# Attention scores on two 64-row groups of TensorE instead of one 128-row contraction of stacked halves, and weighted sums four tiles behind instead of three

## The diff under test

The parts of q and k stay where the splitting writes them: head 0 of a pair on partitions 0 to 63, head 1 on 64 to 127, high and low parts in tiles of their own, and a slot for each of the four pairs. The tile `nat`, the stacked tiles and the 128 copies are gone. The scores of a tile become eight matmuls of 64 rows (four products for each half of 512 keys); the second half of tile n and the first half of tile n+1, which belong to different heads and so to different row groups, are issued in turns. Scores go through a ring of five PSUM banks, two to a tile; every fifth tile has its banks at the two ends of the ring, and there row maximum and exponential are taken in two instructions each. `TP` and `OT` share a bank, and the group statistics move to the `AV` bank. The weighted sum runs four tiles behind, with five buffers of turned numerators and four of numerators ahead of the transpose; the readings of finished outputs move by a step.

```diff
...
-FIRST_PAIR_TURNED = 9
-
-STACK = [0, 1, 0, 2]
...
+SCORE_PRODUCTS = ((HI, HI), (LO, HI), (HI, LO), (LO, LO))
+SCORE_BANKS = 5
...
-LAG = 3
-NPT = 4
-NPHL = 3
+LAG = 4
+NPT = 5
+NPHL = 4
 ND = 6
...
+def banks_of(n):
+
+
+    return 2 * n % SCORE_BANKS, (2 * n + 1) % SCORE_BANKS
...
-        nat = sb("nat", [P, 2, 2, HALF], F16)
-
-        QK = sb("QK", [P, 3, 3, 2, T], F16)
-        QS, KH, KL = QK[:, 0], QK[:, 1], QK[:, 2]
+        QK = sb("QK", [P, PAIRS, 2, 2, T], F16)
...
-        SC = ctx.enter_context(nc.psum_tensor("SC", [P, 2, T], F32))
+        SC = ctx.enter_context(nc.psum_tensor("SC", [P, SCORE_BANKS, HALF], F32))
         AV = ctx.enter_context(nc.psum_tensor("AV", [P, HALF], F32))
-        TP = ctx.enter_context(nc.psum_tensor("TP", [P, 4, P], F32))
-        OT = ctx.enter_context(nc.psum_tensor("OT", [P, HALF], F32))
+        TO = ctx.enter_context(nc.psum_tensor("TO", [P, HALF], F32))
         FB = ctx.enter_context(nc.psum_tensor("FB", [P, HALF], F32))
         SUMS = AV[:, 0:4 * (D + 1)].rearrange("p (k d) -> p k d", d=D + 1)
-        wbank = SC[:].rearrange("p a (b m c) -> p (a b) m c", b=2, c=P)
-        HEAD_BANKS = [FB[:], OT[:]]
-        TAIL_BANKS = [SC[:, m // 2, (m % 2) * HALF:(m % 2 + 1) * HALF] for m in range(4)]
+        MEANS = AV[:, HALF - KC:HALF]
+        TP = TO[:, 0:(ST - ND) * P].rearrange("p (c t) -> p c t", t=P)
+        OT = TO[:, HALF - TG:HALF]
+        wbank = SC[:, 0:4, :].rearrange("p a (m c) -> p a m c", c=P)
+        HEAD_BANKS = [FB[:], TO[:]]
+        TAIL_BANKS = [SC[:, m, :] for m in range(4)]
...
                 self.eng.wait_ge(self.sem, self.n)
-        Q_STACKED, K_STACKED = 4 * 16, 4 * 16
-        PAIR_STACKED = Q_STACKED + K_STACKED
+        def qk_part(part, pair, n):
+
+
+            return QK[:, (pair + 3) % PAIRS, n // 2, part, (n % 2) * HALF:(n % 2 + 1) * HALF]
+
+        def scores_of(n):
+
+
+            h0, h1 = banks_of(n)
+            if h1 == h0 + 1:
+                return [(slice(0, T), SC[:, h0:h1 + 1, :].rearrange("p a s -> p (a s)"))]
+            return [(slice(0, HALF), SC[:, h0, :]), (slice(HALF, T), SC[:, h1, :])]
...
-            def stack_qk(F, b, pair, n):
-                kind, half = n // 2, n % 2
-                cols = slice(half * HALF, half * HALF + HALF)
-                buf = STACK[pair]
-
-                sp.wait_ge(filler_out, QKV_BEFORE[F] + 1)
-                wait(sp, s_done, b * STEPS + [-16, -32, 16, 0][pair])
-                for a in range(2):
-                    rows = slice(a * D, a * D + D)
-                    if kind == 0:
-                        for part in (HI, LO):
-                            sp.dma_start(QS[part * D:part * D + D, buf, a, cols], nat[rows, half, part, :]) \
-                                .then_inc(stacked[half], 16)
-                    else:
-
-                        for z in range(2):
-                            sp.dma_start(QK[z * D:z * D + D, 1:3, buf, a, cols], nat[rows, half, :, :]) \
-                                .then_inc(stacked[half], 16)
-
             for kc in range(KC):
...
-            sp.wait_ge(w_turned, FIRST_PAIR_TURNED)
-            for F, (kind, b, i0, i1) in enumerate(HEAD_FILLERS):
-                if F == NUMBER["qk", 0, 1, 0]:
-
-                    sp.wait_ge(w_turned, 12)
-                if kind == "qk":
-                    stack_qk(F, b, i0, i1)
             for k in range(SLOTS):
...
                 item = finished(n - 2)
-                if item and item[0] == "qk":
-                    stack_qk(NUMBER[item], *item[1:])
-                elif item and item[0] == "proj":
+                if item and item[0] == "proj":
                     store(item)
...
-                nc.tensor.matmul(OT[:, TG:TG + KC], gavg[:], sums[:, stage, :], start=True, stop=True) \
+                nc.tensor.matmul(MEANS, gavg[:], sums[:, stage, :], start=True, stop=True) \
                     .then_inc(stat_out, 1)
-            def scores(b, i):
+            def half_scores(n, half):
+
+                b, i = n // STEPS, n % STEPS
                 pair, t, a = tile_of(b, i)
-                if i % 4 == 0:
-
-                    for half in range(2):
-                        pe.wait_ge(stacked[half], (b * PAIRS + pair + 1) * PAIR_STACKED)
-
-                wait(pe, e_done, b * STEPS + i - 1)
-                for half in range(2):
-                    cols = slice(half * HALF, half * HALF + HALF)
-                    for K, start in ((KH, True), (KL, False)):
-                        last = nc.tensor.matmul(SC[:, i % 2, cols], QS[:, STACK[pair], a, t * P:(t + 1) * P],
-                                                K[:, STACK[pair], a, cols], start=start, stop=not start)
-                last.then_inc(s_done, 1)
+                rows = slice(a * D, a * D + D)
+                bank = banks_of(n)[half]
+                slot = (pair + 3) % PAIRS
+                for j, (pq, pk) in enumerate(SCORE_PRODUCTS):
+                    yield nc.tensor.matmul(SC[:, bank, :], QK[rows, slot, 0, pq, t * P:(t + 1) * P],
+                                           QK[rows, slot, 1, pk, half * HALF:(half + 1) * HALF],
+                                           start=(j == 0), stop=(j == 3))
+
+            def scores(n):
+
+
+                new = n + 1
+                if new < IMAGES * STEPS and new % 4 == 0:
+
+                    b, i = new // STEPS, new % STEPS
+                    pe.wait_ge(filler_out, QKV_BEFORE[NUMBER["qk", b, tile_of(b, i)[0], 3]] + 1)
+
+                wait(pe, e_done, n - 1)
+                second = half_scores(n, 1) if n >= 0 else [None] * 4
+                first = half_scores(new, 0) if new < IMAGES * STEPS else [None] * 4
+                for last, other in zip(second, first):
+                    pass
+                if n >= 0:
+                    (last if other is None else other).then_inc(s_done, 1)
             def transposes(n):
                 pe.wait_ge(e_done, n + 1)
                 wait(pe, tl_done, n)
+                wait(pe, at_read, (n - 5) // 4)
                 for c in range(ND, ST):
                     last = nc.tensor.transpose(TP[:, c - ND, :], Pr[:, n % 2, c * P:(c + 1) * P], id32[:])
                 last.then_inc(t_done, 1)
...
+                wait(pe, tl_done, min(4 * count + 8, IMAGES * STEPS))
...
             pe.wait_ge(w_lo, 16)
-            scores(0, 0)
+            scores(-1)
+            scores(0)
             for b in range(IMAGES):
                 for i in range(STEPS):
                     n = b * STEPS + i
-                    if i + 1 < STEPS:
-                        scores(b, i + 1)
-                    elif b == 0:
-                        scores(1, 0)
+                    if n + 1 < IMAGES * STEPS:
+                        scores(n + 1)
+                    if n % 4 == 1 and n >= 9:
+                        outputs_transposed(n // 4 - 2)
                     if n >= 1:
                         transposes(n - 1)
                     item, lo, hi = portion(b, i)
...
                                 pe.wait_ge(at_done, 16 if item[1] == 0 else 16 + 12)
                         filler(item, lo, hi)
+                    if b == 0 and i - 1 in (MEAN_STEP, VAR_STEP):
+
+                        pe.wait_ge(stat_read, 3 if i - 1 == MEAN_STEP else 4)
+                    if b == 0 and i in (MEAN_STEP, VAR_STEP):
+                        group_average(1, (i == VAR_STEP) * 1)
                     if n >= LAG:
                         weighted_sum(n - LAG)
-                    if n % 4 == 0 and n >= 8:
-                        if b == 0 and i - 1 in (MEAN_STEP, VAR_STEP):
-
-                            pe.wait_ge(stat_read, 3 if i - 1 == MEAN_STEP else 4)
-                        outputs_transposed(n // 4 - 2)
-                    if b == 0 and i in (MEAN_STEP, VAR_STEP):
-                        group_average(1, (i == VAR_STEP) * 1)
             last = IMAGES * STEPS
+            weighted_sum(last - 4)
             transposes(last - 1)
...
                 if n == 1:
                     act.wait_ge(filler_out, len(HEAD_FILLERS))
-                nc.scalar.activation(Pr[:, n % 2], SC[:, n % 2, :], ACT.Exp, bias=nbias[:, n % 4:n % 4 + 1],
-                                     scale=sscale[:, 0:1]).then_inc(e_done, 1)
+                for cols, banks in scores_of(n):
+                    ins = nc.scalar.activation(Pr[:, n % 2, cols], banks, ACT.Exp, bias=nbias[:, n % 4:n % 4 + 1],
+                                               scale=sscale[:, 0:1])
+                ins.then_inc(e_done, 1)
...
-                    hi = nat[:, half, HI, :]
-
-                    wait(act, stacked[half], (b * PAIRS + i0) * PAIR_STACKED + (Q_STACKED if i1 >= 2 else 0))
+                    hi = qk_part(HI, i0, i1)
+
+                    wait(act, s_done, b * 16 * (i0 + 1))
                 nc.scalar.activation(hi, y, ACT.Copy).then_inc(yh_done, 1)
...
                     n = b * STEPS + i
                     numerators(n)
```

(57 more changed lines are left out.)

## The program it belongs to

```python
# x: (16, 512, 32, 32) float32; 32 groups; 8 heads of 64 channels; t = 1024 positions
xn = group_norm(x) * gn_w + gn_b                      # (b, 512, 1024)
qkv = einsum('oc,bct->bot', qkv_w, xn) + qkv_b        # (b, 1536, 1024)
q, k, v = split(qkv.reshape(b * 8, 192, t), 3, axis=1)
scale = 1 / sqrt(sqrt(64))
weight = softmax(einsum('bct,bcs->bts', q * scale, k * scale), axis=-1)
a = einsum('bts,bcs->bct', weight, v)
out = xf + einsum('oc,bct->bot', proj_w, a.reshape(b, 512, t)) + proj_b
```

## The kernel as it stood

| | before |
|---|---|
| median of 3 runs | 529.43 us (527.01 to 564.17) |
| profiled execution | 535.02 us, slowest core's span 533.2 us (cores 520.9 to 533.2) |
| TensorE busy | 457.3 us, 86%, 4746 matmuls |
| VectorE, ScalarE, GpSimd busy | 66%, 71%, 65% |
| score matmuls (L502) | 512, 139.6 us, mean 398 ns |
| DMA transposes PTD<-PHL (L385) | 128, median 4.1 us from issue to landing |
| DMA copies QK<-nat (L399) | 64 of 128 KB and 64 of 64 KB, medians 2.8 and 2.0 us |
| main DMA queue | 80.24 MB, 80.8% of 16 engines' span |

### Profiler output for the unedited kernel

One profiled execution on the slowest core, in us unless ns is written; L12 is line 12 of the kernel. 1 busy time (PEld: TensorE's weight loads), 2 busy tenths in 40 slices (PEclk: granted clock), 3 DMA queues, 4 the chain that ended last, 5 costly groups with the idle time before them and its releaser, 6 DMA issues.

```text
span 533.2 us, 12370 instructions; the slowest of 8 cores (520.9 to 533.2 us)
## 1 busy us (share of the span) xinstructions
PE 457.3 (86%) x4746; PEld 275.1 (52%) x4746; DVE 350.8 (66%) x609; ACT 378.4 (71%) x570; POOL 346.7 (65%) x312
## 2 busy tenths in 40 slices
PE   0029969869999999999999899959989988898996
PEld 0023435326665566666665566526555655465552
DVE  1598826637678866777776677746767766576732
ACT  2646524569987988889987788848778776687730
POOL 1274444276679998687887687846767755667742
PEclk9987868868888888999999999979999999999999
DMA  8933002457988997999987999796998998999983
GB/s 211 239 101 119 2 0 69 123 118 142 166 162 141 177 150 158 186 166 135 157 146 156 180 143 155 159 188 95 168 183 160 169 184 173 183 164 215 198 206 132
DMA packets 225466, 81.04 MB, mean 152 GB/s; under 512 B 205696, under 2 KB 217984, under 8 KB 225408
## 3 DMA queue, kind: packets, MB, share of 16 engines
q1 hardware_dynamic: 223248, 80.24, 80.8%
q10 hardware_dynamic: 2160, 0.01, 0.3%
HBM read 13.12 MB, written 4.19 MB: 32 GB/s over the span
## 4 chain that ended last, share of the span: by engine, by line
PE 46%; DMA 26%; issue 7%; DVE 7%; POOL 4%; SPq 4%; ACT 2%; ACTq 1%; POOLq 0%; DVEq 0%
DMA PTD<-PHL 15%; PE FB L480 15%; PE SC L502 14%; PE AV L534 12%; DMA out_dram<-xres 5%; DMA bp<-in_L_conv_proj_b_dram 4%; PE TP L511 4%; SPq L399 1%; SPq L385 1%; DVE xc L883 1%; DMA QK<-nat 1%; DVE V L850 1%; DVE yf L905 1%; SPq L404 1%; PE OT L543 1%
## 5 line engine op out<-in xcount | busy, mean ns | idle before, releaser
L1068 POOL TENSOR_TENSOR PHL<-Pr,PHL 128x768 f16<-128x768 f32 x128 | 210.8, 1649 | 84.5 <-ACT PHL L691 84.1
L911 DVE TENSOR_REDUCE nmax<-SC 128x1 f32<-128x1024 f32 x128 | 156.6, 1223 | 75.0 <-PE SC L502 74.0
L681 ACT ACTIVATE Pr<-SC,nbias,sscale 128x1024 f32<-128x1024 f32 x128 | 154.2, 1205 | 25.1 <-DVE nbias L912 18.8
L502 PE MATMUL SC<-QK 128*128 128x512 f16 x512 | 139.6, 398 | 14.2 <-issue 6.7
L691 ACT ACTIVATE PHL<-Pr 128x768 f16<-128x768 f32 x128 | 108.2, 845 | 47.3 <-DMA PTD<-PHL 44.3
L534 PEld LDWEIGHTS AV<-V,PTD 128*128 128x128 f16 x2304 | 87.9, 99 | 53.1 <-issue 34.3
L480 PE MATMUL FB<-XN,Wqkv 128*128 128x512 f16 x360 | 102.4, 416 | 5.4 <-DVE yf L902 4.0
L534 PE MATMUL AV<-V,PTD 128*128 128x65 f16 (+1 forms) x2304 | 93.1, 196 | 14.8 <-DMA PTD<-PHL 14.2
L918 DVE TENSOR_TENSOR PTE<-TP,PTE 128x256 f16<-128x256 f32 x128 | 53.7, 419 | 46.0 <-ACT PTE L697 45.5
L502 PEld LDWEIGHTS SC<-QK 128*128 128x128 f16 x512 | 45.0, 101 | 50.5 <-issue 24.5
L480 PEld LDWEIGHTS FB<-XN,Wqkv 128*128 128x128 f16 x360 | 36.9, 105 | 38.3 <-issue 16.8
(11 more groups left out here) (105 smaller groups left out, 434.2 us busy)
## 6 DMA issues: line engine op xcount, KB each, us to landing
QK<-nat SPq DMA_DIRECT2D x64, 128.0 KB, 2.8
xc<-in_x_dram SPq DMA_DIRECT2D x8, 512.0 KB, 4.8
QK<-nat SPq DMA_DIRECT2D x64, 64.0 KB, 2.0
xres<-in_x_dram SPq DMA_DIRECT2D x16, 256.0 KB, 3.6
out_dram<-xres SPq DMA_DIRECT2D x16, 256.0 KB, 3.8
QK<-in_L_conv_qkv_w_dram SPq DMA_DIRECT2D x6, 512.0 KB, 15.5
PTD<-PHL SPq DMA_TRANSPOSE x128, 4.1
PTD<-in_L_conv_proj_w_dram SPq DMA_DIRECT2D x1, 1024.0 KB, 21.0
```

The lines of the kernel that those rows point to most:

```text
L502: last = nc.tensor.matmul(SC[:, i % 2, cols], QS[:, STACK[pair], a, t * P:(t + 1) * P], K[:, STACK[pair], a, cols], start=start, stop=not ...
L681: nc.scalar.activation(Pr[:, n % 2], SC[:, n % 2, :], ACT.Exp, bias=nbias[:, n % 4:n % 4 + 1], scale=sscale[:, 0:1]).then_inc(e_done, 1)
L911: chain(v.tensor_reduce(nmax[:, q:q + 1], SC[:, i % 2, :], AX.X, ALU.max, negate=True))
L1068: v.tensor_tensor(PHL[:, n % NPHL, LO], Pr[:, n % 2, 0:DC], PHL[:, n % NPHL, HI], ALU.subtract).then_inc(pl_done, 1)
```

## Expected

The prediction took TensorE, and where idle its waits for transposed numerators, to bound the 128-step loop: 529 - 15 (idle time) - 3 (loop start) + 6 (mode changes) = 517 us, between 500 and 543.

## On the chip

Slower: a run takes 1.3% more time than it did.

| | before | after |
|---|---|---|
| median in the same set of runs | 532.49 us | 537.6 us (535.61 to 540.52, 4 runs) |
| ratio, 95% interval | 1 | 1.0128 (1.0075 to 1.0182) |
| span of the profiled core | 533.2 us | 536.0 us |
| TensorE busy, mean granted clock of that core | 457.3 us, 0.919 | 483.2 us, 0.936 |
| first score matmul, last score matmul | 98.5, 505.6 us | 97.6, 503.9 us |

What follows compares the result with a forecast made beforehand.

Steps and rivals of the forecast that it cites:

- The step that failed: On TensorE, starting and ending the mode of side-by-side row groups costs an estimated 0.05 us a tile, 6 us over 128 tiles.
- 15 us back from TensorE's waits for late transposes: From 180 to 500 us TensorE idles 21 us; about 15 come back, not all, since transposes keep DMA engines well loaded.
- 3 at the loop's start: At the loop's start the first scores no longer wait for copies, which gives 3 us more.
- the 18 forecast: Expected gains in the loop: about 15 us of TensorE's idle time and 3 us at its start.
- the copies' absence and to the added buffers together: In the loop, removing the copies and allowing one more tile of delay before late transposes stop anyone return about 15 us.
- The forecast's condition: In each tile's scores, if the two row groups really run side by side, eight matmuls take the time of four.
- its strongest way to the other side: Pairs overlap partly, 64-row weight loads exposed: 0.25 us a tile, 32 us instead of 6, about 543 us; no separate chance.
- The split maximum and exponential: Every fifth tile's split work falls on VectorE and ScalarE, busy 87 and 102 of 120 us; it costs little.
- The first stretch: The stretch at a granted clock of 0.79, with TensorE nearly full, gives nothing.

## Looking back

### Why the prediction was wrong

**The main cause.** The changed kernel is 1.3% slower by the ratio (medians 537.6 and 532.5 us) because TensorE pays for going from 128-row to 64-row matmuls and back in each of 128 tiles: 0.11 us on the way in (eight 64-row matmuls take 0.97 us, the four 128-row ones took 0.86) and 0.15 us on the way back, which shows on the transposes that come next (0.37 instead of 0.22 us): their weights, otherwise loaded 0.21 us ahead, are loaded only when they start. With the scores issued as four 128-row matmuls and everything else as changed, which makes other scores but the same work, the kernel took 517.28 us, 20 us less; with one 128-row matmul of 4 columns moved from behind the eight into their middle it took 559.07 instead of 538.66 us, 20 us more. The Trainium skill, in TensorEngine Tiling (Array Packing), Key Properties, says "Changing tiling mode (not just tile) drains the TensorE"; the trace agrees in that each change has a price, 0.11 us in and 0.15 us out.

**The step that failed.** The forecast had this step and sized it wrong: 0.05 us a tile, 6 us in all, an estimate with no row behind it. It measured 0.26 us, 33 us over 128 tiles at full clock. That term alone carries the forecast from 517 to 544 us. It did not come out in full, as taking the 64-row form away brought 20 us and not 33: TensorE's idle time from 80 to 500 us then rose from 4.2 to 14.6 us, so the longer step had hidden waits. Without the form the kernel took 517.28 us and with it 537.6.

**The idle time came back, but much of it was not where the forecast saw it.** The forecast took 15 us back from TensorE's waits for late transposes, and 3 at the loop's start. From 80 to 500 us TensorE's idle time fell from 29.2 to 4.2 us between the slowest cores, and from 23.3 to 4.3 us on average over all eight. Waits for late transposes were only 12.9 us of the 29.2, and 5.4 to 10.6 us on the other cores. Two single stalls, on every core, made up 10.4 us of it. One of 5.35 us stood before the first scores of a new pair of heads, right behind four stacking copies that these scores need; one of 5.05 us near 112 us ended with ScalarE's exponential, after GpSimd had waited for input tiles. Both are gone in the changed kernel. Behind each of them TensorE ran for a while at the lower clock (0.50; four filler matmuls took 1.71 us instead of 0.86), which I estimate from such pieces at 4 us for the two together.

**How far the account closes.** Added work of 33 us, less 19 us of idle time and those 4 us, gives 10 us on an average core; from the first to the last score matmul it was 5.7 us (400.0 to 405.7). The other 4 us are open. The ratio says 7 us for the whole kernel. What the change is worth without the switch is the 517.28 us kernel: ratio 0.9692 to the kernel before, 16.5 us of 534.4. That is close to the 18 forecast, but by luck, since it is made up of other parts: the loop's first score matmul started at 97.6 instead of 98.5 us, 1 us and not 3, and the two stalls were not in the sum.

**Where the relief comes from.** The forecast gave it to the copies' absence and to the added buffers together. With 128-row scores the kernel took 0.9657 (0.96 to 0.9715) of the time before with the old buffers and lag, and 0.9692 (0.9644 to 0.974) with the new ones. So taking the 128 copies out of SyncE's queue and the DMA engines, with the ring of banks that came with it, did it, and the buffers added nothing measurable. The main queue's bytes fell from 80.24 to 67.65 MB, and DMA was off TensorE's list of waits. The copies held TensorE up directly too, by the stall of 5.35 us. Copies and ring were not tried apart, and the old buffers were not tried with the 64-row scores.

**The row groups do run side by side.** The forecast's condition held, and its strongest way to the other side named the right size (0.25 us a tile, 543 us) with the wrong mechanism: weight loads exposed between matmuls of one group. A block of four 64-row matmuls takes 0.54 us, one of eight 0.97, so four more take 0.43, half of 0.86: full rate, with every load between them hidden. What came late was the load of the next instruction behind the block (0.01 us ahead of it, otherwise 0.21). TensorE: Matmul & The Clock Gate of the Trainium skill, The mechanism, has matmuls of different row groups overlap; by that rule eight take the time of four, and the trace agrees within the block.

**The split maximum and exponential.** The forecast said they cost little. With every fifth tile's maximum taken over half of the keys in one instruction the kernel took 531.5 us, 6 us less, about 1%. The room on VectorE was there (70% busy), but it is the length of the way from scores to numerators that counts: two reductions of 0.68 us and a joining whose mean is 0.88 us in place of one reduction of 1.22. The run took away more than the splitting had added, so 6 us is a bound from above; the split exponential was not tried apart. With the shorter TensorE step of 128-row scores the same edit was worth 12 to 16 us on cores at a clock of 0.98 to 1.00, where it was worth about 8 with 64 rows.

**The first stretch.** The forecast had it give nothing, as TensorE was nearly full from 80 to 180 us at a clock of 0.79. It was not: it was busy 91.75 of 100 us, and 5.05 us of the rest were the one stall near 112 us. The changed kernel was busy 98.41 us; the price of the switch, 0.27 us a tile there (1.05 to 1.16 and 0.26 to 0.42), took the gain back.

### What to carry to other kernels

When a matmul's form is changed to fewer rows, count the changes between forms on TensorE, not the matmuls: 0.26 us for each block in and out here, so many small-row matmuls belong in one block. Look at the piece behind the block too, since the return is written down there. And when an engine becomes full, idle time that it gives back can't be read as a gain until the length of its own step is compared before and after. Before idle time is given a cause, its longest single waits are worth a look: here two of them were as large as all the small ones that gave the forecast its reason.

### What the runs showed of the hardware

A TensorTensor of VectorE on one element a partition, with two inputs in SBUF, took from 0.16 to 1.40 us, median 0.94, in 26 tiles of the changed kernel. In 23 of them it ended 0.01 to 0.03 us after an instruction of GpSimd that was running; in the three of 0.16 us GpSimd was idle or within 0.12 us of its instruction's end. The changed kernel, in the timeline (start, length):

```profile
105.28 0.16 DVE L922 TENSOR_TENSOR nmax<-hmax 128x1 f32<-128x1 f32 x1
105.56 1.64 POOL L1080 TENSOR_TENSOR PHL<-Pr,PHL 128x768 f16<-128x768 f32 x1 [0.32 <-ACT PHL L694]
...
442.85 1.64 POOL L1080 TENSOR_TENSOR PHL<-Pr,PHL 128x768 f16<-128x768 f32 x1 [0.17 <-ACT PHL L694]
443.64 0.86 DVE L922 TENSOR_TENSOR nmax<-hmax 128x1 f32<-128x1 f32 x1
```

442.85 + 1.64 = 444.49 and 443.64 + 0.86 = 444.50. SBUF — State Buffer of the Trainium skill, in SBUF: two separate sides, says that a VectorE instruction with two SBUF inputs and a GpSimd one that reads SBUF take a shared pair of ports by an exclusive lock; the trace agrees in all 26 tiles. This is most of what made the joining of two half maxima dear; that was read from the trace and not tried apart.
